# Sums over even and odd experts in two buffers by accumulating DMAs, in a metaformer block with eight experts

## The chip, the cores and the metric

One core of one Trainium2 chip runs the whole program. The metric is device time in microseconds (us) of one execution: lower is better. Traces come from one profiled execution, whose own time stands beside its span below.

## The reference

`x` is (32, 16, 16, 64): 32 images of 256 tokens with 64 channels. A convolution-like mixer is added to `x`, and then a mixture of experts is added to the result. Cut to what matters here:

```python
x = x + conv(ln_c(x))            # projection, softplus steps, B^T (V * dA), C @ KV, layernorm, W_out
t = to_tokens(x)                 # 8192 tokens of 64 channels
f = ln_t(t)
top_w, top_i = top_k(f @ Wg + bg, 2)
w = sum(one_hot(top_i, 8) * softmax(top_w)[..., None], axis=1)      # gates
for e in range(8):
    h = gelu(f @ W1[e] + b1[e])                                     # 64 -> 256
    out = out + w[:, e:e+1] * (h @ W2[e] + b2[e])                   # 256 -> 64
t = t + out
```

All eight experts are computed for every token; the gates of six of them are zero for each token. The change concerns the sum over `e` in the last loop.

## The kernel before

The 32 images are worked in `GROUPS` = 8 groups of four images (1024 tokens). Every engine has its own program, written out by hand, and engines wait for each other through semaphores (`wait_ge`, `then_inc`). After a fill, each engine runs eight turns. Turn g computes the experts of group g and, beside them, the mixer and the gates of later groups: in turn g the gates of group a = g + 1, the mixer of b = g + 2 and c = g + 3, and the input normalization of d = g + 4, as far as these groups exist. A turn has eight phases p. In each, TensorE makes the first products of expert p (line 879), ScalarE their gelu (line 609), and TensorE the second products of expert p - 2 (line 893).

`weigh(g, e)` on VectorE (line 1370) adds the bias to one expert's second product, multiplies by the gates that a DMA has spread over the partitions (`gb`), and writes a tile `wy[e % 4]` of 128 x 512 float32. GpSimd sums these tiles in order into one buffer `acc`: `add_expert` (line 287) runs seven times a group, the first as `acc = wy[0] + wy[1]`, and each waits for the one before. The sums of a group are spread over its own turn and the next: for p of 5 and up, expert p - 4 of group g; for p of 0 to 3, expert p + 4 of group g - 1. In phase 5 of the next turn TensorE transposes the sum (`flip_sum`, line 929), and only then may GpSimd begin `acc` anew for the group in work. VectorE then adds x (`add_x`, line 1379) and SyncE stores the result. In the last turn the last two experts are added by VectorE.

Between the sums, GpSimd's queue holds, in the order of a turn: `finish_mix(a)` (lines 413, 420, 424), `scales(a)` (line 408), `scales_in(d)` (line 387), `low_half(d)` (line 392) and `add_bw(d)` (line 400). `low_half(d)` in phase 7 makes the second half of `us`, which TensorE's `transposes(d)` (line 735) takes at the end of phase 7.

The gates of group a are made in turn g = a - 1. `top_two` finds the two best experts, ScalarE's `tanh_of` their weights, `gate_weights` (lines 1353 to 1360) makes the table `wd`, and TensorE's `flip_gates` (line 919) transposes it, in phase 6 of a turn, or for group 1 in phase 0 of turn 1. The first turn (g = 0) has an order of its own on VectorE, `first_turn`: in its phase 7 it has `top_two(1)`, then `scale_v(3)` (lines 1247 and 1254, two passes over 128 x 1024), then `gate_weights(1)`.

Of the kernel before, what the change touches and what calls it, by code (L numbers as in the profile page):

```python
# [7 lines left out]
ALU = mybir.AluOpType  # L8
# [34 lines left out]
def build(nc, x, W_in, dt_bias, A_log, D_param, ln_gamma, ln_beta, W_out, Wg, bg, W1, b1, W2, b2, out):  # L43
    ctx = ExitStack()
    with ctx:
# [9 lines left out]
        def bank(i):  # L55
# [102 lines left out]
        h32 = [sb(f"h32_{i}", [P, GT]) for i in range(BUFS)]  # L158
        gb = [sb(f"gb{i}", [P, HALF]) for i in range(EXPERTS)]
        wy = [sb(f"wy{i}", [P, HALF]) for i in range(WBUFS)]  # L160
        acc = sb("acc", [P, HALF])
        out_s = sb("out_s", [P, TILES, C])
        gates_dram = nc.dram_tensor("gates_dram", [GROUPS, TILES * EXPERTS, P], F32, kind="Internal").ap()

# [16 lines left out]
            om_ready x1_ready stats2_ready mdiff2_ready m22_ready msum2_ready mq2_ready veps2_ready  # L181
            rstd2_ready xc2_ready xf_ready xs_hi xs_ready xt_psum xt_sbuf logits_psum lg_ready top_ready
            idx_ready gap_ready tanh_ready gates_ready hot_ready hw_ready wd_ready
            wdt_psum wdt_sbuf gates_stored z_psum h_ready mm2_done wy_ready acc_added
            flipped out_ready out_done""".split()
        S = {n: sem(n) for n in names}
        gb_loaded = [sem(f"gb_loaded{e}") for e in range(EXPERTS)]
# [82 lines left out]

            return IMAGES * (g - 1) + b

        def added(g, e):

            return (EXPERTS - 1) * g + e

        def add_expert(eng, g, e):

            eng.wait_ge(S["wy_ready"], EXPERTS * g + e + 1)
            if e == 1:  # L280
                if g > 0:
                    eng.wait_ge(S["flipped"], g)
                first = wy[0]
            else:
                eng.wait_ge(S["acc_added"], added(g, e - 1))
                first = acc
            eng.tensor_tensor(acc[:, :], first[:, :], wy[e % WBUFS][:, :], ALU.add).then_inc(S["acc_added"], 1)  # L287

        N_CONV, N_FFN = 16 * 7, 16 * 4

# [75 lines left out]
        @block.gpsimd  # L366
        def _(pool):
            pool.memset(wc_pad[:, :, :], 0.0).then_inc(wc_zero, 1)
            pool.memset(ident[:, :], 0.0).then_inc(ident_zero, 1)
            pool.memset(ones[:, :], 1.0).then_inc(consts, 1)  # L370
            pool.memset(mean_w[:, :], 1.0 / D_INNER).then_inc(consts, 1)
            pool.memset(neg_half[:, :], -0.5).then_inc(consts, 1)
            pool.memset(kvt[:, :], 0.0).then_inc(consts, 1)
            pool.memset(wg_hi[:, :], 0.0).then_inc(consts, 1)
            pool.memset(wg_lo[:, :], 0.0).then_inc(consts, 1)
            for e in range(EXPERTS):
                pool.memset(iota8[:, e:e + 1], float(e)).then_inc(consts, 1)
            pool.wait_ge(ident_zero, 1)
            pool.affine_select(out=ident[:, :], in_=ident[:, :], compare_op=ALU.not_equal, fill=1.0, base=0,
                               pattern=[[-1, P]], channel_multiplier=1).then_inc(ident_ready, 1)  # L380

            def scales_in(g):

                pool.wait_ge(S["veps_ready"], g + 1)
                if g > 0:
                    pool.wait_ge(S["u_ready"], g)
                pool.tensor_tensor(rstd[:, :], veps[:, :], neg_half[:, :], ALU.pow).then_inc(S["rstd_ready"], 1)  # L387

            def low_half(g):

                pool.wait_ge(S["us_hi"], g + 1)
                pool.tensor_tensor(us[:, :, C:2 * C], u[:, :, :], us[:, :, 0:C], ALU.subtract).then_inc(S["us_ready"], 1)

            def add_bw(g):

                if g == 0:
                    pool.wait_ge(prep_act, PREP_BW)
                pool.wait_ge(S["xc_ready"], g + 1)
                xg = group_of(x1, g, TILES * C).rearrange("p (t c) -> p t c", c=C)
                pool.tensor_tensor(xg, xg, bw[:, :].unsqueeze(1).to_broadcast([P, TILES, C]),  # L400
                                   ALU.add).then_inc(S["xbw_ready"], 1)

            def scales(g):

                pool.wait_ge(S["veps2_ready"], g + 1)
                if g > 0:
                    pool.wait_ge(S["xf_ready"], g)
                pool.tensor_tensor(rstd2[:, :], veps2[:, :], neg_half[:, :], ALU.pow).then_inc(S["rstd2_ready"], 1)  # L408

            def inner_scales(g):  # L410

                pool.wait_ge(S["veps_y_ready"], g + 1)
                pool.tensor_tensor(rstd_y[:, :], veps_y[:, :], neg_half[:, :], ALU.pow).then_inc(S["rstd_y_ready"], 1)  # L413

            def finish_mix(g):

                inner_scales(g)
                pool.wait_ge(S["rstd_y_ready"], g + 1)
                pool.wait_ge(S["o_copied"], copied(g, IMAGES))
                pool.tensor_tensor(om[:, :, :], o_s[:, :, :], over(rstd_y, C), ALU.mult).then_inc(S["om_ready"], 1)  # L420
                pool.wait_ge(S["om_ready"], g + 1)
                pool.wait_ge(S["xbw_ready"], g + 1)
                xg = group_of(x1, g, TILES * C)
                pool.tensor_tensor(xg, xg, flat(om), ALU.add).then_inc(S["x1_ready"], 1)  # L424

            pool.wait_ge(consts, 6 + EXPERTS)

            def fill():
                scales_in(0)
                scales_in(1)  # L430
                scales_in(2)
                add_bw(0)
                inner_scales(0)
                pool.wait_ge(S["x1_ready"], 1)
                add_bw(1)
                scales(0)
                scales_in(3)

            def turn(g):
                a, d = g + 1, g + 4  # L440
                for p in range(EXPERTS):
                    if p >= 5:
                        add_expert(pool, g, p - 4)
                    if p < 4 and g > 0:
                        add_expert(pool, g - 1, p + 4)
                    if p == 0 and has(a):
                        finish_mix(a)
                        if g == 0:
                            add_bw(2)
                    if p == 1 and has(a):  # L450
                        scales(a)
                    if p == 5 and g == 0:
                        add_bw(3)
                    if p == 5 and has(d):
                        scales_in(d)
                    if p == 7 and has(d):
                        low_half(d)
                        add_bw(d)
                if g == GROUPS - 1:
                    for e in range(4, EXPERTS - LATE):  # L460
                        add_expert(pool, g, e)

            fill()
            turns(turn)
# [255 lines left out]
        def _(pe):  # L720
# [199 lines left out]

            def flip_sum(g):

                pe.wait_ge(S["acc_added"], added(g, EXPERTS - 1))
                if g < GROUPS - 2:
                    pe.wait_ge(S["lg_ready"], g + 3)
                else:
                    pe.wait_ge(S["wdt_sbuf"], GROUPS)
                for q in range(TILES // 2):
                    ins = pe.transpose(sum_p[:, q * P:(q + 1) * P], acc[:, q * P:(q + 1) * P], ident[:, :])  # L929
                ins.then_inc(S["flipped"], 1)  # L930

            def last_second_product():
# [13 lines left out]
            def last_flip_sum():  # L946

                for part in range(2):
                    pe.wait_ge(S["acc_added"], added(GROUPS - 1, EXPERTS - 1) + part)
                    if part == 0:  # L950
                        pe.wait_ge(S["out_ready"], GROUPS - 1)
                    for q in range(2):
                        ins = pe.transpose(last_sum[part][:, q * P:(q + 1) * P],
                                           acc[:, part * CHUNK + q * P:part * CHUNK + (q + 1) * P], ident[:, :])
                    ins.then_inc(S["flipped"], 1)

            pe.wait_ge(ident16_ready, 1)
# [133 lines left out]
        def _(dve):  # L1091
# [270 lines left out]
            def weigh(g, e):  # L1362

                dve.wait_ge(S["mm2_done"], EXPERTS * g + e + 1)
                dve.wait_ge(gb_loaded[e], 32 * (g + 1))
                if e >= WBUFS:
                    dve.wait_ge(S["acc_added"], added(g, max(e - WBUFS, 1)))
                elif g > 0:
                    dve.wait_ge(S["acc_added"], added(g - 1, e + EXPERTS - WBUFS))
                dve.scalar_tensor_tensor(out=wy[e % WBUFS][:, :], in0=y_p[e % 2], scalar=b2_c[:, e:e + 1], in1=gb[e][:, :],  # L1370
                                         op0=ALU.add, op1=ALU.mult).then_inc(S["wy_ready"], 1)

            def add_x(g):
# [10 lines left out]
            def weigh_last(part):  # L1384
# [2 lines left out]
                cols = slice(part * CHUNK, (part + 1) * CHUNK)  # L1387
                dve.wait_ge(S["mm2_done"], EXPERTS * GROUPS + part)
                dve.wait_ge(gb_loaded[e], 32 * GROUPS)
                dve.wait_ge(S["acc_added"], added(g, e - WBUFS))  # L1390
                dve.scalar_tensor_tensor(out=wy[e % WBUFS][:, cols], in0=last_y[part][:, 0:CHUNK], scalar=b2_c[:, e:e + 1],
                                         in1=gb[e][:, cols], op0=ALU.add, op1=ALU.mult).then_inc(S["wy_ready"], 1)

            def add_last(part):
# [1 line left out]
                g, e = GROUPS - 1, EXPERTS - 1  # L1396
                cols = slice(part * CHUNK, (part + 1) * CHUNK)
                dve.wait_ge(S["wy_ready"], EXPERTS * GROUPS + part)
                dve.wait_ge(S["acc_added"], added(g, e - 1) + part)
                dve.tensor_tensor(acc[:, cols], acc[:, cols], wy[e % WBUFS][:, cols],  # L1400
                                  ALU.add).then_inc(S["acc_added"], 1)

            def add_last_x(part):
# [57 lines left out]
            def first_turn():  # L1461
# [3 lines left out]
                for p in range(2, EXPERTS):  # L1465
# [18 lines left out]
                        scale_in(4)  # L1484
                    if p == 7:
                        top_two(1)
                        scale_v(3)
                        gate_weights(1)

            def turn(g):  # L1490
                a, b, c, d = g + 1, g + 2, g + 3, g + 4
# [79 lines left out]
```

## Time and profile before

| | us |
|---|---|
| median of three runs | 315.44 (315.16 to 315.48) |
| profiled execution | 314.11 |
| its span, first to last instruction | 312.3 |

| engine | busy, us | share of the span |
|---|---|---|
| TensorE, matmuls (PE) | 288.9 | 92% |
| TensorE, weight loads (PEld) | 127.9 | 41% |
| VectorE (DVE) | 224.9 | 72% |
| ScalarE (ACT) | 213.5 | 68% |
| GpSimd (POOL) | 151.4 | 48% |

The sums on line 287 are 54 instructions on GpSimd with 75.3 us together, half of what GpSimd does. TensorE's mean granted clock is 0.989 of full speed. Matmuls are pipelined, so "busy" says that TensorE had work, not that it ran at its peak; idle time of an engine is worth something only where the engine that sets the end waits for it. DMA-issuing instructions don't count as busy.

### The profile page before, as it was taken

The numbers are of one execution on the slowest core, as the hardware profiler recorded it, in microseconds if no ns is written. First come the engines' busy times: TensorE is split into PE (matmuls) and PEld (weight loads), VectorE is DVE, ScalarE is ACT, GpSimd is POOL, SyncE is SP. The second block draws the span as 40 slices with busy tenths as digits, with TensorE's granted clock in tenths as the row PEclk, the third lists the DMA queues.
The fourth block names the chain that finished last, engine by engine and source line by source line (L and its number), as shares of the span: only waits on it lengthen the run. The fifth ranks groups of instructions, "written<-read, shape, count | busy, mean of one in ns | idle before, by whom it ended". The sixth has DMA issues, their size and how long they took to land.

```text
span 312.3 us, 6681 instructions
## 1 busy us (share of the span) xinstructions
PE 288.9 (92%) x2307; PEld 127.9 (41%) x2307; DVE 224.9 (72%) x720; ACT 213.5 (68%) x418; POOL 151.4 (48%) x125
## 2 busy tenths in 40 slices
PE   2987978999799999999999999999999999999995
PEld 2876843543243344343444334343434323323232
DVE  4997894799558896989699896787767465922135
ACT  1454597697479776977788777976667676556650
POOL 5242425737650498409970798137802681433061
PEclk9999799999799999999999999999999999999999
DMA  3990001820173127101630146012720173127111
GB/s 86 212 189 8 3 0 34 192 52 0 29 176 73 36 61 181 35 2 49 164 98 3 38 118 128 28 35 48 164 65 16 42 172 79 35 60 181 37 34 34
DMA packets 48065, 23.38 MB, mean 75 GB/s; under 512 B 6928, under 2 KB 47520, under 8 KB 48032
## 3 DMA queue, kind: packets, MB, share of 16 engines
q1 hardware_dynamic: 47152, 22.92, 30.9%
q8 instruction: 18, 0.29, 0.4%
q10 hardware_dynamic: 880, 0.05, 0.2%
q14 instruction: 15, 0.12, 0.1%
HBM read 20.59 MB, written 2.36 MB: 73 GB/s over the span
## 4 chain that ended last, share of the span: by engine, by line
PE 58%; DVE 8%; ACT 7%; issue 6%; POOL 2%; DVEq 0%; ACTq 0%; POOLq 0%
PE bank L893 28%; PE bank L879 20%; ACT h L609 4%; PE bank L848 2%; ACT L539 2%; PE bank L782 2%; DVE hw L1357 1%; DVE wd L1360 1%; PE bank L808 1%; PE bank L864 1%; PE bank L908 1%; PE bank L816 1%; ACT L543 1%; PE bank L929 1%; POOL rstd L408 1%
## 5 line engine op out<-in xcount | busy, mean ns | idle before, releaser
L609 ACT ACTIVATE h<-bank,b_c 128x1024 f32<-128x1024 f32 x128 | 136.2, 1113 | 40.3 <-PE bank L879 39.5
L893 PE MATMUL bank<-h,w_s 128*64 128x512 f32 x504 | 123.3, 611 | 0.0
L1370 DVE SCALAR_TENSOR_TENSOR wy<-bank,b_c,gb 128x512 f32<-128x512 f32 x63 | 46.8, 746 | 48.3 <-PE bank L893 48.2
L879 PE MATMUL bank<-xt,w_hi 64*128 64x512 f16 x512 | 76.9, 379 | 1.0 <-ACT h L609 0.7
L287 POOL TENSOR_TENSOR acc<-acc,wy 128x512 f32<-128x512 f32 x46 | 65.2, 1417 | 14.6 <-DVE wy L1370 12.0
L893 PEld LDWEIGHTS bank<-h,w_s 128*64 128x64 f32 x504 | 30.9, 137 | 52.4 <-issue 50.3
L287 POOL TENSOR_TENSOR acc<-wy 128x512 f32<-128x512 f32 x8 | 10.1, 1268 | 84.5 <-PE bank L929 83.0
L879 PE MATMUL bank<-xt,w_lo 64*128 64x512 f16 x256 | 48.6, 376 | 0.0
L879 PEld LDWEIGHTS bank<-xt,w_hi 64*128 64x128 f16 x512 | 19.4, 94 | 42.2 <-ACT h L609 18.7
L1097 DVE BATCH_NORM_STATS2 st<-x 128x6 f32<-128x64 f32 x128 | 17.7, 212 | 16.9 <-POOL x L424 13.2
L387 POOL TENSOR_TENSOR rstd<-veps,neg_half 128x8 f32<-128x8 f32 x8 | 14.2, 1773 | 23.1 <-DVE veps L1111 22.0
L413 POOL TENSOR_TENSOR rstd_y<-veps_y,neg_half 128x8 f32<-128x8 f32 x8 | 13.2, 1645 | 21.2 <-DVE veps_y L1314 20.9
L962 PE MATMUL bank<-ident 128*128 128x128 f16 x199 | 15.5, 244 | 5.6 <-DVE ident L1150 5.6
L575 ACT ACTIVATE sq<-bank 128x128 f32<-128x128 f32 x64 | 17.2, 282 | 2.3 <-PE bank L848 2.0
L879 PEld LDWEIGHTS bank<-xt,w_lo 64*128 64x128 f16 x256 | 12.5, 94 | 15.1
L408 POOL TENSOR_TENSOR rstd<-veps,neg_half 128x8 f32<-128x8 f32 x8 | 14.0, 1749 | 6.6 <-DVE veps L1111 6.6
L523 ACT ACTIVATE v<-bank 128x384 f32<-128x384 f32 (+1 forms) x24 | 11.0, 461 | 9.0 <-PE bank L782 9.0
L962 PEld LDWEIGHTS bank<-ident 128*128 128x128 f16 x199 | 14.4, 113 | 6.1 <-DVE ident L1150 5.6
L848 PE MATMUL bank<-rg,ut 128*128 128x192 bf16 x64 | 13.1, 250 | 3.8 <-DVE lg L1328 1.5
L513 ACT COPY ut<-bank 128x1024 f16<-128x1024 f16 x8 | 8.1, 1014 | 11.5 <-PE bank L735 11.5
L400 POOL TENSOR_TENSOR x<-x,bw 128x512 f32<-128x512 f32 x8 | 13.1, 1638 | 1.7 <-DVE x L1307 1.7
L575 ACT ACTIVATION_READ_ACCUMULATOR sq<-bank 128x1 f32 x64 | 13.7, 214 | 0.0
(138 smaller groups left out, 420.2 us busy)
## 6 DMA issues: line engine op xcount, KB each, us to landing
gb<-gates_dram SPq DMA_DIRECT2D x128, 128.0 KB, 4.8
out_dram<-out_s SPq DMA_DIRECT2D x7, 256.0 KB, 2.3
w<-in_L_ffn_W_dram SPq DMA_DIRECT2D x2, 512.0 KB, 6.0
x<-in_x_dram SPq DMA_DIRECT2D x2, 256.0 KB, 3.1
x<-in_x_dram SPq DMA_DIRECT2D x1, 512.0 KB, 3.9
w_s<-in_L_ffn_W_dram SPq DMA_DIRECT2D x1, 512.0 KB, 7.8
gates_dram<-wdt SPq DMA_DIRECT2D x8, 32.0 KB, 1.8
out_dram<-out_s SPq DMA_DIRECT2D x2, 128.0 KB, 1.8
```

Of the source, the lines that this page charges most:

```text
L287: eng.tensor_tensor(acc[:, :], first[:, :], wy[e % WBUFS][:, :], ALU.add).then_inc(S["acc_added"], 1)
L387: pool.tensor_tensor(rstd[:, :], veps[:, :], neg_half[:, :], ALU.pow).then_inc(S["rstd_ready"], 1)
L408: pool.tensor_tensor(rstd2[:, :], veps2[:, :], neg_half[:, :], ALU.pow).then_inc(S["rstd2_ready"], 1)
L413: pool.tensor_tensor(rstd_y[:, :], veps_y[:, :], neg_half[:, :], ALU.pow).then_inc(S["rstd_y_ready"], 1)
L575: ins = act.activation(sq[:, j, :], yo_p(g, b)[:, j * RG:j * RG + D_INNER], ACT.Square, accum_out=ssq[:, t:t + 1])
L609: act.activation(h32[c % BUFS][:, :], z_p[c % 2][:, :], ACT.Gelu, bias=b1_c[:, c:c + 1], scale=1.0 / WSCALE).then_inc(S["h_ready"], 1)
L848: ins = pe.matmul(yo_p(g, b)[:, j * RG:(j + 1) * RG], ut[g % 3][:, t * P:(t + 1) * P], w[:, b * RG:(b + 1) * RG], start=(j == 0 and w is r ...
L879: ins = pe.matmul(z_p[c % 2][:, k * HALF:(k + 1) * HALF], w[rows, c * P:(c + 1) * P], xt[g % 2][rows, part * HALF:(part + 1) * HALF], star ...
L893: ins = pe.matmul(y_p[e % 2][k * C:(k + 1) * C, :], w2_s[:, c, :], h32[c % BUFS][:, k * HALF:(k + 1) * HALF], start=(c == HALVES * e), sto ...
L962: pe.matmul(to[:, 0:P], ident16[:, :], ident16[:, :], start=True, stop=True)
L1097: ins = dve.bn_stats(s[:, t, :], src[:, t * C:(t + 1) * C])
L1370: dve.scalar_tensor_tensor(out=wy[e % WBUFS][:, :], in0=y_p[e % 2], scalar=b2_c[:, e:e + 1], in1=gb[e][:, :], op0=ALU.add, op1=ALU.mult).t ...
```

## The change

For groups 0 to 6, the results of experts 0 and 1 are weighted straight into two buffers, and those of the others are added to them by DMAs that add to their target, issued from GpSimd: experts 2, 4, 6 to the even buffer, 3, 5, 7 to the odd one. Each DMA waits for the one before it on the same buffer. GpSimd then adds the odd buffer to the even one (`merge_sums`, in phase 4 of the next turn), and `flip_sum` waits for that. There are two such pairs of buffers, for even and odd groups, so the first results of a group no longer wait for `flip_sum` of the group before. GpSimd's queue has the DMAs of experts 5, 6 and 7 of the group before in phases 0 to 2, behind `finish_mix`, and those of experts 2, 3 and 4 of the group in work in phases 5 to 7; in phase 7 the DMA stands ahead of `low_half`. Group 7 is summed by GpSimd as before, into one buffer, a phase earlier. VectorE's `weigh` waits for the DMA that read its tile before. In the first turn, `gate_weights(1)` comes ahead of `scale_v(3)`.

```diff
-        acc = sb("acc", [P, HALF])
+        acc = [[sb(f"acc{i}{k}", [P, HALF]) for k in range(2)] for i in range(2)]
...
+        by_dma = ("even_by_dma", "odd_by_dma")
+        def wait_dma(eng, g, e):
+            eng.wait_ge(S[by_dma[e % 2]], 16 * (3 * g + e // 2))
+        def add_by_dma(pool, g, e):
+            pool.wait_ge(S["wy_ready"], EXPERTS * g + e + 1)
+            if e > 3 or g > 0:
+                wait_dma(pool, g, e - 2)
+            pool.dma_start(acc[g % 2][e % 2][:, :], wy[e % WBUFS][:, :], accum_op=ALU.add).then_inc(
+                S[by_dma[e % 2]], 16)
+        def merge_sums(pool, g):
+            wait_dma(pool, g, EXPERTS - 2)
+            wait_dma(pool, g, EXPERTS - 1)
+            pool.tensor_tensor(acc[g % 2][0][:, :], acc[g % 2][0][:, :], acc[g % 2][1][:, :],
+                               ALU.add).then_inc(S["sums_merged"], 1)
         def add_expert(eng, g, e):
             eng.wait_ge(S["wy_ready"], EXPERTS * g + e + 1)
-            if e == 1:
-                if g > 0:
-                    eng.wait_ge(S["flipped"], g)
-                first = wy[0]
-            else:
-                eng.wait_ge(S["acc_added"], added(g, e - 1))
-                first = acc
-            eng.tensor_tensor(acc[:, :], first[:, :], wy[e % WBUFS][:, :], ALU.add).then_inc(S["acc_added"], 1)
+            if e > 1:
+                eng.wait_ge(S["acc_added"], e - 1)
+            eng.tensor_tensor(acc[g % 2][0][:, :], acc[g % 2][0][:, :], wy[e % WBUFS][:, :],
+                              ALU.add).then_inc(S["acc_added"], 1)
...
             def turn(g):                                   # GpSimd
                 a, d = g + 1, g + 4
                 for p in range(EXPERTS):
-                    if p >= 5:
-                        add_expert(pool, g, p - 4)
-                    if p < 4 and g > 0:
-                        add_expert(pool, g - 1, p + 4)
                     if p == 0 and has(a):
                         finish_mix(a)
                         if g == 0:
                             add_bw(2)
+                    if p < 3 and g > 0:
+                        add_by_dma(pool, g - 1, p + 5)
+                    if p == 4 and g > 0:
+                        merge_sums(pool, g - 1)
                     if p == 1 and has(a):
                         scales(a)
                     if p == 5 and g == 0:
                         add_bw(3)
                     if p == 5 and has(d):
                         scales_in(d)
+                    if p >= 5 and g < GROUPS - 1:
+                        add_by_dma(pool, g, p - 3)
+                    if p >= 4 and g == GROUPS - 1:
+                        add_expert(pool, g, p - 3)
                     if p == 7 and has(d):
                         low_half(d)
                         add_bw(d)
...
             def flip_sum(g):
-                pe.wait_ge(S["acc_added"], added(g, EXPERTS - 1))
+                pe.wait_ge(S["sums_merged"], g + 1)
...
             def weigh(g, e):
-                if e >= WBUFS:
-                    dve.wait_ge(S["acc_added"], added(g, max(e - WBUFS, 1)))
-                elif g > 0:
-                    dve.wait_ge(S["acc_added"], added(g - 1, e + EXPERTS - WBUFS))
-                dve.scalar_tensor_tensor(out=wy[e % WBUFS][:, :], in0=y_p[e % 2], scalar=b2_c[:, e:e + 1], in1=gb[e][:, :],
+                if e == 0 and g > 1:
+                    dve.wait_ge(S["flipped"], g - 1)
+                if g == GROUPS - 1 and 0 < e < WBUFS:
+                    wait_dma(dve, g - 1, e + WBUFS)
+                elif g == GROUPS - 1 and e > WBUFS:
+                    dve.wait_ge(S["acc_added"], e - WBUFS)
+                elif g > 0 and e in (2, 3):
+                    wait_dma(dve, g - 1, e + WBUFS)
+                elif g < GROUPS - 1 and e > WBUFS + 1:
+                    wait_dma(dve, g, e - WBUFS)
+                direct = e < (2 if g < GROUPS - 1 else 1)
+                to = acc[g % 2][e] if direct else wy[e % WBUFS]
+                dve.scalar_tensor_tensor(out=to[:, :], in0=y_p[e % 2], scalar=b2_c[:, e:e + 1], in1=gb[e][:, :],
...
                     if p == 7:                             # VectorE, first_turn
                         top_two(1)
+                        gate_weights(1)
                         scale_v(3)
-                        gate_weights(1)
```

## Rows read from the trace of the kernel before

**Rows 1.** Busy time by stretch: its length, then PE, PEld, DVE, ACT, POOL, clock, DMA.
```profile
75.00:86.70 11.70, 9.70 (x85) 3.93 (x81) 7.62 (x41) 6.50 (x12) 6.51 (x6) 0.85 0.12 27
154.40:188.20 33.80, 33.55 (x265) 13.54 (x263) 29.10 (x87) 26.84 (x53) 20.81 (x15) 1.00 0.28 74
...
80.00:84.10 4.10, 4.10 (x16) 1.26 (x17) 0.64 (x1) 0.87 (x3) 3.90 (x3) 0.58 0.06 16
```
**Rows 2.** Waits over the whole span: who waited for whom: us, times, longest us.
```profile
PE bank L919 <- DVE wd L1360: 6.1, 5, 2.0
```
**Rows 3.** Timeline of TensorE, end of the first turn: start, duration, what [idle before].
```profile
75.92 0.62 PE L735 MATMUL bank<-ident,us 128*128 128x128 f16 x8
...
79.94 0.30 PE L919 MATMUL bank<-ident,wd 128*64 128x128 f32 x1 [2.00 <-DVE wd L1360]
...
80.70 3.45 PE L893 MATMUL bank<-h,w_s 128*64 128x512 f32 x8
```
**Rows 4.** Timeline of VectorE and ScalarE in the same stretch.
```profile
76.53 1.22 DVE L1247 TENSOR_TENSOR v<-v,da 128x1024 f32<-128x1024 f32 x1
77.78 1.23 DVE L1254 TENSOR_TENSOR v_lo<-v 128x1024 f16<-128x1024 f32 x1
...
79.66 0.23 DVE L1360 TENSOR_TENSOR wd<-hw 128x64 f32<-128x64 f32 x1
...
75.52 0.21 ACT L594 ACTIVATE half_tanh<-gap 128x8 f32<-128x8 f32 x1
```
**Rows 5.** Timelines of GpSimd, VectorE and TensorE in turn 4; the last row: turn 6.
```profile
209.12 2.67 POOL L287 TENSOR_TENSOR acc<-acc,wy 128x512 f32<-128x512 f32 x2
...
209.18 1.29 DVE L1357 TENSOR_TENSOR hw<-hot,gate 128x64 f32<-128x64 f32 x1
...
210.65 1.23 DVE L1360 TENSOR_TENSOR wd<-hw 128x64 f32<-128x64 f32 x1
...
211.93 0.30 PE L919 MATMUL bank<-ident,wd 128*64 128x128 f32 x1 [0.66 <-DVE wd L1360]
...
273.82 0.30 PE L919 MATMUL bank<-ident,wd 128*64 128x128 f32 x1 [1.10 <-DVE wd L1360]
```
**Rows 6.** Timelines, first turn and turn 3; then two lines' times (ns min/median/max, starts).
```profile
67.77 1.65 POOL L387 TENSOR_TENSOR rstd<-veps,neg_half 128x8 f32<-128x8 f32 x1 [5.31 <-DVE veps L1111]
...
180.02 1.16 POOL L392 TENSOR_TENSOR us<-u,us 128x512 f16<-128x512 f32 x1 [0.36 <-DVE us L1195]
181.15 2.25 POOL L400 TENSOR_TENSOR x<-x,bw 128x512 f32<-128x512 f32 x1
...
179.87 0.74 DVE L1370 SCALAR_TENSOR_TENSOR wy<-bank,b_c,gb 128x512 f32<-128x512 f32 x1
...
175.49 1.94 PE L893 MATMUL bank<-h,w_s 128*64 128x512 f32 x8
...
181.30 0.62 PE L735 MATMUL bank<-ident,us 128*128 128x128 f16 x8
...
L1126 DVE TENSOR_TENSOR u<-xc,rstd x8: 680/1174/1660, 7.9 to 176.9; 128x512 f32<-128x512 f32 x8
...
L1195 DVE CAST us<-u x8: 426/900/1386, 8.7 to 178.6; 128x512 f16<-128x512 f32 x8
```
**Rows 7.** DMA issues: a timeline row of SyncE, then the page's: KB, us to landing.
```profile
177.98 0.49 SPq L332 DMA_DIRECT2D gates_dram<-wdt  x1
...
out_dram<-out_s SPq DMA_DIRECT2D x7, 256.0 KB, 2.3
...
x<-in_x_dram SPq DMA_DIRECT2D x1, 512.0 KB, 3.9
w_s<-in_L_ffn_W_dram SPq DMA_DIRECT2D x1, 512.0 KB, 7.8
```
**Rows 8.** Timelines in turn 3: weighting of group 2's last expert, transposition of its sum.
```profile
158.26 0.75 DVE L1370 SCALAR_TENSOR_TENSOR wy<-bank,b_c,gb 128x512 f32<-128x512 f32 x1
...
173.06 0.66 PE L929 MATMUL bank<-ident,acc 128*128 128x128 f32 x4
```

More of the change, by code:

```diff
@@ L183, in build @@
             idx_ready gap_ready tanh_ready gates_ready hot_ready hw_ready wd_ready
-            wdt_psum wdt_sbuf gates_stored z_psum h_ready mm2_done wy_ready acc_added
+            wdt_psum wdt_sbuf gates_stored z_psum h_ready mm2_done wy_ready acc_added even_by_dma odd_by_dma sums_merged
             flipped out_ready out_done""".split()
@@ L271, in copied @@
             return IMAGES * (g - 1) + b
-        def added(g, e):
-            return (EXPERTS - 1) * g + e
+        by_dma = ("even_by_dma", "odd_by_dma")
[12 more added lines that the diff above has]
+                               ALU.add).then_inc(S["sums_merged"], 1)
         def add_expert(eng, g, e):
             eng.wait_ge(S["wy_ready"], EXPERTS * g + e + 1)
-            if e == 1:
-                if g > 0:
-                    eng.wait_ge(S["flipped"], g)
-                first = wy[0]
-            else:
-                eng.wait_ge(S["acc_added"], added(g, e - 1))
-                first = acc
-            eng.tensor_tensor(acc[:, :], first[:, :], wy[e % WBUFS][:, :], ALU.add).then_inc(S["acc_added"], 1)
+            if e > 1:
+                eng.wait_ge(S["acc_added"], e - 1)
+            eng.tensor_tensor(acc[g % 2][0][:, :], acc[g % 2][0][:, :], wy[e % WBUFS][:, :],
+                              ALU.add).then_inc(S["acc_added"], 1)
         N_CONV, N_FFN = 16 * 7, 16 * 4
@@ L459, in turn @@
                 if g == GROUPS - 1:
-                    for e in range(4, EXPERTS - LATE):
+                    for e in range(5, EXPERTS - LATE):
                         add_expert(pool, g, e)
@@ L928, in flip_sum @@
                 for q in range(TILES // 2):
-                    ins = pe.transpose(sum_p[:, q * P:(q + 1) * P], acc[:, q * P:(q + 1) * P], ident[:, :])
+                    ins = pe.transpose(sum_p[:, q * P:(q + 1) * P], acc[g % 2][0][:, q * P:(q + 1) * P], ident[:, :])
                 ins.then_inc(S["flipped"], 1)
@@ L948, in last_flip_sum @@
                 for part in range(2):
-                    pe.wait_ge(S["acc_added"], added(GROUPS - 1, EXPERTS - 1) + part)
+                    pe.wait_ge(S["acc_added"], EXPERTS - 1 + part)
                     if part == 0:
@@ L953, in last_flip_sum @@
                         ins = pe.transpose(last_sum[part][:, q * P:(q + 1) * P],
-                                           acc[:, part * CHUNK + q * P:part * CHUNK + (q + 1) * P], ident[:, :])
+                                           acc[(GROUPS - 1) % 2][0][:, part * CHUNK + q * P:part * CHUNK + (q + 1) * P], ident[:, :])
                     ins.then_inc(S["flipped"], 1)
@@ L1389, in weigh_last @@
                 dve.wait_ge(gb_loaded[e], 32 * GROUPS)
-                dve.wait_ge(S["acc_added"], added(g, e - WBUFS))
+                dve.wait_ge(S["acc_added"], e - WBUFS)
                 dve.scalar_tensor_tensor(out=wy[e % WBUFS][:, cols], in0=last_y[part][:, 0:CHUNK], scalar=b2_c[:, e:e + 1],
@@ L1398, in add_last @@
                 dve.wait_ge(S["wy_ready"], EXPERTS * GROUPS + part)
-                dve.wait_ge(S["acc_added"], added(g, e - 1) + part)
-                dve.tensor_tensor(acc[:, cols], acc[:, cols], wy[e % WBUFS][:, cols],
+                dve.wait_ge(S["acc_added"], e - 1 + part)
+                dve.tensor_tensor(acc[g % 2][0][:, cols], acc[g % 2][0][:, cols], wy[e % WBUFS][:, cols],
                                   ALU.add).then_inc(S["acc_added"], 1)
```

## The prediction

> **What bounds the kernel now.** I read the page first, then busy time by stage, the waits of TensorE, and the timelines of the places that the waits name. TensorE is the bound. In a full turn (one group of four images) it is busy 33.55 of 33.80 us, the other engines far less [rows 1]. So an edit pays only where TensorE stands idle, and it costs wherever it makes TensorE wait. The list of TensorE's waits has one large entry: the transposition of the gates (`flip_gates`) waits for VectorE's `wd`, 6.1 us in five instances [rows 2]. Four of them lie where the diff reaches.
>
> The first is at the end of the first turn. TensorE stands 2.00 us at line 919, and then the eight products of one expert take 3.45 us [rows 3] where they take 1.94 us elsewhere [rows 6]. In that stretch the granted clock was 0.58, a mixture of the 1.2 and 2.4 GHz levels, and in turn 3 it was 1.00 [rows 1]. The stop is thus paid twice: 2.00 us of idle and 3.45 - 1.94 = 1.51 us of slow clock behind it, 3.51 us.
>
> The other three are in turns 4, 5 and 6. After GpSimd has been let go by `flip_sum`, its sums run at 209.12 for 2.67 us, two of them back to back. VectorE's `hw` and `wd`, small products that want the gates, take 1.29 and 1.23 us just then [rows 5], where `wd` takes 0.23 us with GpSimd idle [rows 4]. `wd` ends at 211.88, as the second sum ends at 211.79: VectorE is held until GpSimd is through. TensorE idles 0.66 us for it in turn 4, the like in turn 5, and 1.10 us in turn 6 [rows 5]: 2.42 us.
>
> **The change part by part.**
>
> *Gates ahead of scaling v, first turn.* Nothing is added. VectorE's two passes of `scale_v(3)` run at 76.53 and 77.78 for 1.22 and 1.23 us, and `wd` only ends at 79.89; the tanh that the gates need was done at 75.73 [rows 4]. With the order turned, `wd` ends some 2.45 us earlier, at 77.4. TensorE gets to the transposition at 79.94 - 2.00 = 77.94 [rows 3]. So the wait of 2.00 us goes, and with it, I take it, the slow clock. What is moved back is `scale_v(3)`, to an end near 79.9. It is used a whole expert's work later by `kv_of(3)`, so it costs nothing. Gain 3.51 us; 2.00 if the clock falls anyway.
>
> *GpSimd's sums in turns 0 to 6.* Seven sums a group go; six accumulating DMAs and one sum (`merge_sums`) come. The first result of each half is weighted straight into its buffer. GpSimd's own time is no bound (20.81 of 33.80 us in turn 3 [rows 1]), so the saving there is worth nothing by itself. What counts is that no sum is run while `hw` and `wd` of turns 4 to 6 are made: at that point GpSimd then only issues one DMA, for expert 3. Without the hold `wd` would end about 1.06 + 1.00 us earlier (1.29 - 0.23 and 1.23 - 0.23), more than the longest of the three stops, so all 2.42 us go. Gain 2.42 us. If an issue holds VectorE as a sum does, there is one of them where two sums were, so I still take the 2.42; at worst half of it stays.
>
> *The added chain: DMA, merge, `flip_sum`.* Weights of the last expert end at 159.01, `flip_sum` begins at 173.06 [rows 8], 14.05 us later. Between them must go one DMA and one merge. A sum takes 1.34 us (2.67 for two [rows 5]). A 256 KB store lands in 2.3 us, a 512 KB load of x in 3.9 and the slowest 512 KB load in 7.8 [rows 7]; an accumulating DMA of 256 KB reads its source and its target, so 3.9 is nearest, and I keep 2.3 and 7.8 as the ends. Even 7.8 + 1.34 and 2.25 for the issue leave 2.7 us. Hidden. VectorE's new waits, for DMAs issued most of a turn or two experts earlier, have as much room.
>
> *What is queued behind the DMAs on GpSimd.* This is the only place where the change can cost. `low_half(g + 4)` now stands behind the DMA of expert 4, which waits for that expert's weighting and for the DMA of expert 2 to land. TensorE's `transposes(g + 4)` waits for it, and it was nearly late before: in turn 3 it ended at 181.18 and TensorE took it at 181.30 [rows 6].
>
> Turns 1 to 3, by turn 3: expert 4's product ends at 175.49 + 1.94 = 177.43. VectorE came to weight it only at 179.87, because u and its cast before it were stretched to 1.65 and 1.39 us by GpSimd; free of it they take 0.68 and 0.43 [rows 6]. So 1.9 us come back, the weighting runs from about 177.9 to 178.6, the DMA is issued, and `low_half` takes 1.16 us. It is ready at 179.8 plus the issue time i. With i up to 1.5 us TensorE at 181.30 doesn't notice. But VectorE's scaling of v starts at 178.6, and its two passes and GpSimd hold each other alternately (GpSimd's addition at 181.15 takes 2.25 us beside them [rows 6], against 1.34 above). If GpSimd comes after the first pass has ended, it waits for the second: ready near 182.2, 0.9 us late, three times 2.7 us.
>
> The issue time i isn't in this trace. The nearest rows are SyncE's issue of 0.49 us [rows 7] and GpSimd's slowest instruction on such a tile, 2.25 us [rows 6]. I take about 1 us, near to the shorter, since no data pass through GpSimd. Then i is inside the first pass and costs 0; bounds 0 and 2.7 us.
>
> The Trainium skill (DMA: Bandwidth & Descriptors, Specifications) gives about 1 us to the first byte on GpSimd's path; by it the sum is the same.
>
> First turn: GpSimd's queue is free at 67.77 + 1.65 = 69.42 [rows 6]. It issues experts 2 and 3, waits for 2 to land (69.42 + 3.9 = 73.3), issues 4 (74.3) and runs `low_half` until 75.5. TensorE comes for it at 75.92 [rows 3]. Cost 0 with 0.4 us to spare. With i = 2.25 and a landing of up to twice that it would be 77.3, 1.4 us late; a landing of 7.8 us makes 80.6, 4.7 us late.
>
> *Sum.* -2.00 - 1.51 - 2.42 + 0 = -5.93 us. The profiled execution took 314.11 us, with a span of 312.3, so it becomes 308.2. The median shown, 315.44, lies 1.33 above the profiled one; taken from the median, 309.5 us.
>
> **The rivals.**
>
> *Late `low_half` (A).* An issue of over 1.2 us puts GpSimd behind VectorE's second pass in turns 1 to 3: -5.93 + 2.7 = -3.2, 312.2 us. With a slow landing in the first turn, another 1.4: 313.6. For it: slack of 0.12 us in the rows before. Against: VectorE regains 1.9 us there.
>
> *VectorE starves the issue (B).* In the rows a GpSimd instruction waits for VectorE's running pass (2.25 for 1.34 us). If the issue is held like that, the DMA of expert 4 waits for both passes of v: ready at 178.6 + 2.45 + 1.0 + 1.16 = 183.2, 1.9 us late, 5.7 in three turns: -5.93 + 5.7, 315.2 us. For it: the passes start as the DMA may. Against: what holds GpSimd in these rows are sums that read two tiles.
>
> The Trainium skill (SBUF — State Buffer, SBUF: two separate sides) has such a rule that speaks against this change: VectorE's two-port modes keep GpSimd from writing its DMA descriptors. It adds (Who interferes with whom) that a `tensor_tensor` takes only the read side; by that B would not come with the passes of v. The held gates and sums of the trace agree with the lock itself; no run here shows an issue.
>
> *The issue itself is slow (C), the other sign.* Each issue occupies GpSimd for i; in the first turn three stand ahead of `low_half`. With i = 3 it is ready at 69.42 + 9 + 1.16 = 79.6, TensorE idles 3.7 instead of 2.0 us and the slow clock returns: +1.7. In turns 1 to 3 it is ready at 178.6 + 3 + 1.16 = 182.8, 1.5 us late each, +4.4. With -2.42 that is +3.7, 319.1 us. Counted so, per turn i - 1.54 and in the first turn 3i - 7.3, with 2.42 on the other side, it decides from i = 2.4 us, just over the slowest GpSimd row.
>
> *The DMAs don't relieve VectorE (D).* If the issue for expert 3 holds the gates of turns 4 to 6 as long as two sums did, only the first turn's 3.51 us are won: 311.9 us.
>
> **How the numbers follow.** The sum: chance 0.48, 308.6 to 310.6. A: 0.19, to 313.6. D: 0.06. B: 0.07. C: 0.16, with its milder forms between 316.1 and 320. A gain beyond 308.6, from small waits of TensorE that I left alone: 0.04. I predict 309.5. The range 308.6 to 314.6 takes in the sum, A and D, and leaves B, C and the gain beyond. About 0.2% (0.6 us) is what a measurement here can tell from no change. Faster: the sum, A, D, the gain beyond and a little of B, 0.78; same: most of B, 0.06; slower: C, 0.16.
>
> **What would show it.** Right: in the first turn no wait at line 919, the granted clock at 1.00 between 78 and 84 us; `hw` and `wd` at some 0.2 us in turns 4 to 6, with no wait of TensorE for `wd`; turns 1 to 3 still 33.8 us long; `flip_sum` not waiting for `merge_sums`. Wrong: a wait of `transposes` for `low_half` (line 392) of 0.9 us a turn is A, over 1.5 us with short issues B, with issues of over 2 us on GpSimd C; `wd` still over 1 us in turns 4 to 6 is D. A clock that stays low in the first turn with no stop before it would take back 1.51 us.

## The result, and the profile after

| | before | after |
|---|---|---|
| median, us | 315.30 (314.31 to 315.48, 4 runs) | 309.88 (309.68 to 310.32, 4 runs) |
| ratio, 95% interval | | 0.9836 (0.9813 to 0.9860) |
| profiled execution, us | 314.11 | 309.89 |
| its span, us | 312.3 | 308.1 |
| GpSimd busy, us | 151.4 | 126.3 |
| VectorE busy, us | 224.9 | 200.2 |

The change is 1.6% faster, 0.4 us above the forecast of 309.5 and inside the range. Lines have moved in the new kernel: first products are line 896, second products 910, `transposes` 752, `flip_gates` 936, `flip_sum` 946, `kv_of` 825, the accumulating DMAs 284, `merge_sums` 291, `low_half` 405, `add_bw` 413, the gates 1356 (`gap`) to 1377 (`wd`), `scale_v` 1264 and 1271.

Busy time by stretch in the kernel after (length, then PE, PEld, DVE, ACT, POOL, granted clock, DMA share, GB/s), to be held against [rows 1]: the end of the first turn, and turn 3.

```profile
75.00:86.70 11.70, 10.57 (x95) 4.43 (x93) 8.55 (x30) 8.16 (x14) 6.58 (x7) 1.00 0.24 44
153.30:187.14 33.84, 33.59 (x267) 13.56 (x265) 24.92 (x88) 26.91 (x53) 16.33 (x15) 1.00 0.57 117
```

Turn 3 is as full as before and as long. The granted clock at the end of the first turn is 1.00 (2.4 GHz) all through, where it was 0.85 with a stretch of 0.58. But in those 11.70 us TensorE still lacks 1.13 us. The list of TensorE's waits, against [rows 2], and TensorE's timeline in the first turn, against [rows 3]:

```profile
PE bank L936 <- DVE wd L1377: 2.9, 2, 1.8
```
```profile
76.84 0.62 PE L752 MATMUL bank<-ident,us 128*128 128x128 f16 x8
...
79.99 0.30 PE L936 MATMUL bank<-ident,wd 128*64 128x128 f32 x1 [1.13 <-DVE wd L1377]
...
80.62 1.94 PE L910 MATMUL bank<-h,w_s 128*64 128x512 f32 x8
```

Of the five waits for `wd` two are left: one in the fill, which the change doesn't touch, and 1.13 us in the first turn. Behind it the eight products take 1.94 us, not 3.45. What held `wd` shows on the timelines of VectorE and GpSimd in that place (against [rows 4] and [rows 6]):

```profile
74.69 2.88 DVE L1356 TENSOR_TENSOR gap<-top 128x8 f32<-128x8 f32 x1
...
69.68 1.95 POOL L284 DMA_DIRECT2D acc<-wy  x2
74.26 0.85 POOL L284 DMA_DIRECT2D acc<-wy  x1 [2.63 <-DMA acc<-wy]
74.82 1.48 POOL L405 TENSOR_TENSOR us<-u,us 128x512 f16<-128x512 f32 x1
75.94 1.58 POOL L413 TENSOR_TENSOR x<-x,bw 128x512 f32<-128x512 f32 x1
```

A difference of 128 x 8 numbers, the first step from the two best logits to the gates, takes 2.88 us. It begins at 74.69 and ends at 77.57, as `add_bw` ends at 77.52. GpSimd runs `low_half` and `add_bw` there because it had idled 2.63 us for the DMA of expert 2 to land before it could issue that of expert 4.

In turn 4 the gates are free of GpSimd: VectorE's, GpSimd's and TensorE's timelines, against [rows 5]. In turns 5 and 6 too `hw` takes 0.23 and 0.22 us.

```profile
207.15 0.23 DVE L1374 TENSOR_TENSOR hw<-hot,gate 128x64 f32<-128x64 f32 x1
...
207.55 0.22 DVE L1377 TENSOR_TENSOR wd<-hw 128x64 f32<-128x64 f32 x1
...
206.48 0.85 POOL L284 DMA_DIRECT2D acc<-wy  x1 [3.33 <-DVE wy L1395]
...
209.61 0.30 PE L936 MATMUL bank<-ident,wd 128*64 128x128 f32 x1
```

The accumulating DMAs: their group on the page, what they were waited for, and their summary by line (issue time in ns, us to landing).

```profile
POOL acc L291 <- DMA acc<-wy: 34.3, 7, 5.8
...
L284 POOL DMA_DIRECT2D acc<-wy x42: 850/907/1186, 69.7 to 280.8; - x42
...
DMA to landing us min/median/max: 3.3/5.2/8.7
```

GpSimd waits 34.3 us in all before its seven merges, and nobody waits for the merges: `flip_sum` has no wait in TensorE's list. In turn 3 it is transposed at 171.47, and the merge ended at 165.12 (163.83 + 1.29).

**Where the time went.** Three points that every version shares cut the execution into parts: `transposes` of the first turn, `kv_of(3)` behind it, and the last second products. From the chain of waits (start, duration), the last two of these points, before, then after:

```profile
86.05 0.69 PE bank L808 x24
...
302.26 3.61 PE bank L893 x16
```
```profile
84.46 0.69 PE bank L825 x24
...
298.04 3.61 PE bank L910 x16
```

`transposes` began at 75.92 [rows 3] and at 76.84. So the first turn's stretch was 10.13 us and is 7.62, and the rest was 216.21 and is 213.58. The gains are 2.51 and 2.63 us, 5.14 together. `transposes` itself came 0.92 us later than before. The same happened where the code up to it is that of before (76.93 us with the new order alone, below), and with one and the same kernel, run twice, it began at 76.82 and at 75.74. The granted clock between 30 and 38 us was 0.79 before and 0.57 after, and 0.58 to 1.00 in the profiles of the other versions. So the part ahead of `transposes` scatters by over 1 us from one execution to the next, and the experiments are compared by these two stretches as well as by medians.

### The profile page after: what moved, and what is told of

The parts are those of the page before. It is cut to its first block, busy times and chain, and to the rows that moved or that the text cites. A ratio compares the mean times of both kernels' runs of the same rounds, so it can differ in the third digit from the quotient of the medians.

```text
span 308.1 us, 6679 instructions
## 1 busy us (share of the span) xinstructions
PE 288.8 (94%) x2307; PEld 130.0 (42%) x2307; DVE 200.2 (65%) x720; ACT 213.5 (69%) x418; POOL 126.3 (41%) x125
## 4 chain that ended last, share of the span: by engine, by line
PE 67%; ACT 9%; issue 5%; DVE 5%; ACTq 0%; DVEq 0%
PE bank L910 31%; PE bank L896 23%; ACT h L626 5%; PE bank L865 3%; PE bank L799 2%; ACT L556 2%; PE bank L946 1%; PE bank L881 1%; ACT L560 1%; PE bank L825 1%; PE bank L925 1%; PE bank L833 1%; DVE gap L1356 1%; DVE idx L1358 1%; PE bank L936 1%
## 5 line engine op out<-in xcount | busy, mean ns | idle before, releaser
L910 PE MATMUL bank<-h,w_s 128*64 128x512 f32 x504 | 121.8, 605 | 0.0
L1395 DVE SCALAR_TENSOR_TENSOR wy<-bank,b_c,gb 128x512 f32<-128x512 f32 x48 | 35.8, 748 | 60.8 <-PE bank L910 57.7
L284 POOL DMA_DIRECT2D acc<-wy x42 | 37.3, 936 | 74.1 <-DVE wy L1395 49.7
L291 POOL TENSOR_TENSOR acc<-acc 128x512 f32<-128x512 f32 x7 | 8.9, 1267 | 34.3 <-DMA acc<-wy 34.3
L1395 DVE SCALAR_TENSOR_TENSOR acc<-bank,b_c,gb 128x512 f32<-128x512 f32 x15 | 11.2, 747 | 6.9 <-PE bank L910 6.9
L1271 DVE TENSOR_TENSOR v_lo<-v 128x1024 f16<-128x1024 f32 x6 | 14.1, 2354 | 0.2
```

What stands on the lines that cost most here:

```text
L284: pool.dma_start(acc[g % 2][e % 2][:, :], wy[e % WBUFS][:, :], accum_op=ALU.add).then_inc(S[by_dma[e % 2]], 16)
L910: ins = pe.matmul(y_p[e % 2][k * C:(k + 1) * C, :], w2_s[:, c, :], h32[c % BUFS][:, k * HALF:(k + 1) * HALF], start=(c == HALVES * e), sto ...
L1271: dve.tensor_tensor(v_lo[:, :], v[g % 2][:, :], v_hi[g % 2], ALU.subtract).then_inc(S["vs_ready"], 1)
L1395: dve.scalar_tensor_tensor(out=to[:, :], in0=y_p[e % 2], scalar=b2_c[:, e:e + 1], in1=gb[e][:, :], op0=ALU.add, op1=ALU.mult).then_inc(S[" ...
```

## The experiments

Before was timed again beside them: median 315.09 us for the first four, 314.19 for the others.

**The old order of the first turn, with the new sums.**

```diff
                     if p == 7:                             # VectorE, first_turn
                         top_two(1)
-                        gate_weights(1)
                         scale_v(3)
+                        gate_weights(1)
```

> The change with VectorE's old order in the first turn: scaling v ahead of the gates again. Theory G (the whole gain lies at the gates): the two passes of 1.22 and 1.23 us come between again, TensorE's wait for wd in the first turn grows from 1.13 to about 3.6 us, 312.3 us; if a stop of that length brings the slow clock back, another 1.5, 313.9 us. Theory L (what pays is the load taken off VectorE, 224.9 to 200.2 us busy, and off GpSimd): the order is worth little, 309.9 to 310.5 us.

Measured: 313.53 us (312.15 to 315.68), ratio 0.9967 (0.9940 to 0.9994). From `transposes` to `kv_of(3)` 10.74 us, the rest 213.58. TensorE's timeline:

```profile
80.56 0.30 PE L936 MATMUL bank<-ident,wd 128*64 128x128 f32 x1 [2.56 <-DVE wd L1377]
...
81.19 3.63 PE L910 MATMUL bank<-h,w_s 128*64 128x512 f32 x8
```

The new sums alone win the whole 2.63 us of turns 4 to 6 and lose 0.61 us in the first turn: VectorE is held there here too (`hot`, 2.10 us for a pair that takes 0.36), and the stop grows from the 2.00 us of before to 2.56 us, not to the 3.6 that were expected. The slow clock is back behind it.

**The new order alone, in the kernel before.**

> The kernel before with the new order of the first turn alone; all sums stay on GpSimd, in one buffer. Theory G: no wait for wd in the first turn and no slow clock after it, 3.5 us off 315.3: 311.8 us; if the slow clock is not tied to the stop, only 2.0: 313.3 us. The waits of 0.66, 0.66 and 1.10 us in turns 4 to 6 stay. Theory L: 315 us.

Measured: 311.48 us (311.32 to 311.99), ratio 0.9897 (0.9861 to 0.9933). The stretches: 6.42 and 216.23 us. TensorE's waits, and its timeline in the first turn:

```profile
PE bank L919 <- DVE wd L1360: 4.2, 4, 1.8
```
```profile
78.88 0.30 PE L919 MATMUL bank<-ident,wd 128*64 128x128 f32 x1
```

The reordering alone takes away stop and slow clock (the eight products behind it take 1.94 us): 10.13 - 6.42 = 3.71 us, where 3.51 were predicted. The sums leave 1.20 of it on the table (7.62 against 6.42). The three stops of turns 4 to 6 are there as before.

**`low_half` and `add_bw` ahead of the DMA of expert 4.** The change, with one move in phase 7, run twice (the second time beside the last three versions).

```diff
+                    if p == 7 and has(d):
+                        low_half(d)
+                        add_bw(d)
                     if p >= 5 and g < GROUPS - 1:
                         add_by_dma(pool, g, p - 3)
...
-                    if p == 7 and has(d):
-                        low_half(d)
-                        add_bw(d)
```

> The change with low_half and add_bw ahead of the DMA of expert 4 in phase 7. Theory H (the rest of the first turn's wait, 1.13 us, comes from the DMA of expert 4, whose wait pushes low_half and add_bw onto VectorE's gap, which was held 2.88 us): gap takes some 0.2 us, no wait for wd, 308.8 us. Rival: gap is held by something else, or the gates then meet the DMA: 309.9 us. A later DMA of expert 4 (by some 2.6 us) has nobody who waits for it under both.

> The change with low_half and add_bw ahead of the DMA of expert 4, once more, beside the version without DMAs. Theory G2: the two agree within 0.5 us, both near 309. If DMAs free more than the gates, this one is faster by a microsecond or more.

Measured: 308.80 us (307.68 to 309.10), ratio 0.9800 (0.9769 to 0.9830); again, 307.89 (307.58 to 308.87), ratio 0.9806 (0.9777 to 0.9835). The stretches: 6.42 and 213.57 us, in both. VectorE, GpSimd and TensorE in the first turn:

```profile
74.66 0.17 DVE L1356 TENSOR_TENSOR gap<-top 128x8 f32<-128x8 f32 x1
...
71.12 1.68 POOL L405 TENSOR_TENSOR us<-u,us 128x512 f16<-128x512 f32 x1
...
73.67 1.18 POOL L284 DMA_DIRECT2D acc<-wy  x1
...
78.77 0.30 PE L936 MATMUL bank<-ident,wd 128*64 128x128 f32 x1
```

`gap` takes 0.17 us instead of 2.88, beside the issue of the same DMA. So it was not the issue by itself that held VectorE in the first turn; `gap` was held where the two operations stood right behind the issue, at the time to which the wait for a landing had pushed them. The DMA of expert 4 came no later for the move, as had been expected, but 0.59 us earlier (73.67): the two operations fit into the wait for the landing. One thing stays open: the hold sets in a little ahead of the recorded start of `low_half`, while the issue still runs, by 0.13 us in the change (74.69 against 74.82) and by 0.44 us in the version with idle sums below (75.12 against 75.56; `gap` took 3.17 us). By the stretches this version is 1.20 us faster than the change, and so is the one without DMAs below.

**Sums put back at the gates.** Three sums per turn that serve nothing, in turns 4 to 6, begun by `flip_sum` as the old ones were.

```diff
+                    if p == 5 and g in (4, 5, 6):
+                        pool.wait_ge(S["flipped"], g)
...
+                        for n in range(3):
...
+                            pool.tensor_tensor(spare[:, :], w1_2[:, 0:HALF], w1_2[:, HALF:GT],
+                                               ALU.add).then_inc(S["spare_done"], 1)
```

> The change with three idle sums of the old size (two constant tiles into a spare one) on GpSimd in turns 4, 5 and 6, begun by flip_sum as the old ones were. Theory G: hw and wd are held for over 1 us each again, TensorE waits 0.7, 0.7 and 1.1 us for wd, 2.4 us more: 312.3 us. Theory L or another source of the gain in turns 4 to 6 (the double buffer, the DMAs): 309.9 us.

Measured: 312.11 us (311.26 to 312.97), ratio 0.9904 (0.9867 to 0.9942), against 0.9836 without them: 2.1 us of 315. The stretches: 7.91 and 215.93 us. TensorE's timeline in turns 4 and 6 (turn 5 again has 0.58), and VectorE and GpSimd in turn 4:

```profile
210.98 0.30 PE L945 MATMUL bank<-ident,wd 128*64 128x128 f32 x1 [0.58 <-DVE wd L1386]
...
272.68 0.30 PE L945 MATMUL bank<-ident,wd 128*64 128x128 f32 x1 [1.00 <-DVE wd L1386]
...
208.29 1.25 DVE L1383 TENSOR_TENSOR hw<-hot,gate 128x64 f32<-128x64 f32 x1
...
206.79 4.05 POOL L478 TENSOR_TENSOR spare<-w 128x512 f32<-128x512 f32 x3 [2.92 <-PE bank L955]
```

The three stops are back with 0.58 + 0.58 + 1.00 = 2.16 us, where there were 2.42, and the stretch is 2.35 us longer than the 213.58 of the change. It is GpSimd's sums at that time that make them.

**Two buffers without DMAs.** The kernel before with the new order and a second `acc` for odd groups; all sums stay with GpSimd.

```diff
-        acc = sb("acc", [P, HALF])
+        acc = [sb(f"acc{i}", [P, HALF]) for i in range(2)]
...
             if e == 1:
-                if g > 0:
-                    eng.wait_ge(S["flipped"], g)
+                if g > 1:
+                    eng.wait_ge(S["flipped"], g - 1)
```

> The kernel before with two changes only: the new order of the first turn, and two buffers for the sums, by even and odd groups, so that the first sum of a group doesn't wait for flip_sum of the group before. All sums stay on GpSimd, no DMA adds. Theory G2 (in turns 4 to 6 it matters only that sums don't bunch up behind flip_sum; one sum between an expert's weights and the gates leaves room): the sums of experts 1 and 2 are done before the gates, one of 1.27 us holds them, wd ends near 209.8 where TensorE comes at 211.2: no wait, 309.1 us, as good as with DMAs. Theory D (only taking the sums off GpSimd frees the gates): the waits of 0.66, 0.66 and 1.10 us stay in part, 310.5 to 311.5 us.

Measured: 308.92 us (307.75 to 309.24), ratio 0.9814 (0.9786 to 0.9842). The stretches: 6.42 and 213.58 us. What GpSimd's sums waited for, in the summary of line 287 of the kernel before and of this one, and VectorE and GpSimd at the gates of turn 4 here:

```profile
  PE bank L929: 83.0, 7
  DVE wy L1370: 13.5, 9
```
```profile
  DVE wy L1370: 80.2, 30
```
```profile
206.81 0.22 DVE L1357 TENSOR_TENSOR hw<-hot,gate 128x64 f32<-128x64 f32 x1
...
205.34 1.27 POOL L287 TENSOR_TENSOR acc<-acc,wy 128x512 f32<-128x512 f32 x1 [2.92 <-DVE wy L1370]
...
209.64 2.18 POOL L287 TENSOR_TENSOR acc<-acc,wy 128x512 f32<-128x512 f32 x1 [3.03 <-DVE wy L1370]
```

All that the changed kernel gains, and the 1.20 us that it loses, is had without a single accumulating DMA. In the kernel before, the sums of a new group waited 83.0 us in seven places for `flip_sum` to read `acc`, and then ran in a row, across the gates. With a second buffer each sum runs when its tile is weighted, at 205.34 and 209.64, and the gates of 206.8 to 207.4 lie between. No sum holds them, where one had been expected to. The median is 1.03 us above the second one of the version with `low_half` first (307.89), where at most 0.5 us had been expected. But the times of both versions fall partly near 307.8 and partly near 309, the stretches agree within 0.01 us, and of the 1.39 us between the two profiled executions 1.38 lie ahead of `transposes` (77.12 and 75.74).

**Each DMA in two halves.** The change, with every accumulating DMA cut into two of 256 columns.

```diff
+            for k in range(2):
+                cols = slice(k * CHUNK, (k + 1) * CHUNK)
-            pool.dma_start(acc[g % 2][e % 2][:, :], wy[e % WBUFS][:, :], accum_op=ALU.add).then_inc(
+                pool.dma_start(acc[g % 2][e % 2][:, cols], wy[e % WBUFS][:, cols], accum_op=ALU.add).then_inc(
```

> The change with every accumulating DMA split into two of half the columns, so that GpSimd issues twice as many. An issue took 0.85 to 0.91 us. If it is a fixed cost, an expert costs 1.8 us: in turns 1 to 3 low_half then falls behind VectorE's second pass and comes 0.5 us late each (rival A of the prediction), and 1.2 us late in the first turn: 311.4 to 312.6 us. If it goes with the bytes, 309.9 us, and no wait of transposes.

Measured: 311.16 us (311.01 to 311.58), ratio 0.9894 (0.9862 to 0.9926). The stretches: 8.10 and 214.20 us. The DMAs by line, then GpSimd, VectorE and TensorE in turn 2:

```profile
L286 POOL DMA_DIRECT2D acc<-wy x84: 850/1178/1883, 70.1 to 283.6; - x84
```
```profile
144.34 1.75 POOL L286 DMA_DIRECT2D acc<-wy  x2 [2.55 <-DVE wy L1397]
145.44 1.84 POOL L407 TENSOR_TENSOR us<-u,us 128x512 f16<-128x512 f32 x1
...
145.21 4.38 DVE L1273 TENSOR_TENSOR v_lo<-v 128x1024 f16<-128x1024 f32 x1
...
147.34 0.62 PE L754 MATMUL bank<-ident,us 128*128 128x128 f16 x8
```

Half the bytes cost no less to issue (850 ns at least). With 1.75 us of issue ahead of it, `low_half` ends at 147.28, and `transposes` starts 0.21 us late in each of turns 1 to 3: they last 34.05 us, not 33.84. That is the wait of rival A at a quarter of its price, and less than the 0.5 us expected. In the first turn `transposes` starts late by as much, which the 8.10 us don't hold, and the stop behind it is 1.61 us. The median lies 0.24 us below the expected 311.4.

**One chain of seven DMAs a group, no merge.** Every DMA waits for the one before it.

```diff
-            if e > 3 or g > 0:
-                wait_dma(pool, g, e - 2)
-            pool.dma_start(acc[g % 2][e % 2][:, :], wy[e % WBUFS][:, :], accum_op=ALU.add).then_inc(
-                S[by_dma[e % 2]], 16)
+            if e > 1 or g > 0:
+                wait_dma(pool, g, e - 1)
+            pool.dma_start(acc[g % 2][0][:, :], wy[e % WBUFS][:, :], accum_op=ALU.add).then_inc(
+                S["even_by_dma"], 16)
```

> The change with one chain of seven accumulating DMAs a group in place of two chains of three and a merge, each waiting for the one before, experts 1 to 3 in phases 5 to 7 and 4 to 7 in phases 0 to 3. A DMA lands 5.2 us after its issue (3.3 to 8.7). In the first turn low_half stands behind the third of the chain: with 5.2 us each it ends near 82, and TensorE comes at 76.8: about 5 us late, 314 to 316.5 us with the slow clock; with 3.3 us each 1.9 us late, 311.8 us. In the later turns the chain ends about when flip_sum comes; every microsecond that it is late costs one, seven times.

Measured: 334.52 us (333.13 to 336.28), ratio 1.0648 (1.0602 to 1.0694), far beyond what was expected. GpSimd's waits, the DMAs by line, the engines' shares of the chain that ended last, and GpSimd's timeline:

```profile
POOL acc L282 <- DMA acc<-wy: 134.1, 38, 6.5
...
L282 POOL DMA_DIRECT2D acc<-wy x49: 850/859/1042, 68.9 to 311.2; - x49
...
DMA to landing us min/median/max: 3.2/3.6/6.9
...
DMA 49%; POOL 13%; issue 9%; PE 6%; DVE 2%; POOLq 0%; DVEq 0%
...
109.44 0.91 POOL L282 DMA_DIRECT2D acc<-wy  x1 [2.81 <-DMA acc<-wy]
113.36 0.85 POOL L282 DMA_DIRECT2D acc<-wy  x1 [3.01 <-DMA acc<-wy]
```

The expectation left out that each landing is waited for in GpSimd's own queue, where it holds all other work too. Consecutive issues stand 3.9 us apart in these rows (113.36 - 109.44), seven make 27 us, and the DMAs issued at 97.13 and 104.09 took 6.4 and 4.8 us. With the rest of GpSimd's turn that comes to more than 33.8 us: `rstd_y` stands in the chain at 120.55, 156.34 and 192.38, so two turns lasted 35.8 and 36.0. The bound moves from TensorE (67% of the chain after the change) to the DMAs' landing, and `transposes` waits for `low_half` up to 3.5 us. In the change GpSimd waits less for landings: 24.4 us in eight waits before its issues and 34.3 in seven before its merges, against 134.1 in 38 here.

## Why the prediction came out as it did

**The first turn: the place was right, 1.00 us was missed.** "In the first turn no wait at line 919" failed: 2.51 of 3.51 us came. The step that failed is the one on "what is queued behind the DMAs on GpSimd", first turn, "cost 0 with 0.4 us to spare". Its timing held roughly: the DMA of expert 4 was issued at 74.26 (forecast 73.3, as GpSimd came 0.3 us later and this issue 4.6 us, not 3.9, behind that of expert 2), and `transposes` was indeed not late: `low_half` ended at 76.30, 0.54 us ahead of it. But only TensorE was asked who waits for the delayed `low_half`. The delay also moved `low_half` and `add_bw`, 2.7 us of operations that read two tiles (74.82 to 77.52), so far back that the first step of the gates met both of them. In the kernel before it met `add_bw` alone:

```profile
73.81 1.28 POOL L400 TENSOR_TENSOR x<-x,bw 128x512 f32<-128x512 f32 x1
...
74.19 0.93 DVE L1339 TENSOR_TENSOR gap<-top 128x8 f32<-128x8 f32 x1
```

There `add_bw` ended at 75.09, 0.83 us ahead of `transposes`; in the change it ended 0.68 us behind its start. The reordered kernel alone shows the full price of the old order, 3.71 us; moving `low_half` ahead of the DMA gives all of it back. That the slow clock goes with the stop was right: it was not paid behind 1.13 us. `scale_v(3)`, moved back, ended at 82.34 (81.11 + 1.23), ahead of `kv_of(3)` at 84.39.

**Turns 4 to 6: right, for a wider reason.** 2.63 us against 2.42 forecast, and none of the three stops is left. The idle sums brought 2.16 us of stops back, which shows the cause. What the prediction credited to the DMAs, though, the second buffer does alone. The prediction had named `flip_sum` as what lets GpSimd go; the row for it, 83.0 us of waiting in the summary of line 287, was there to be read.

**The issue: right.** Estimated at 1 us, measured at 0.91 (0.85 to 1.19). With that C is out, which needed 2.4 us. D is out: the issue at 206.48 still runs when `hw` begins, and `hw` takes 0.23 us. B is out: at 176.93 in turn 3 the DMA of expert 4 was issued in 0.85 us beside the first pass of v (176.55 to 177.77).

The Trainium skill (SBUF — State Buffer, Who interferes with whom) infers that a `tensor_tensor` takes only the read side of the pair of ports that VectorE shares with GpSimd, and that writing DMA descriptors needs the write side. This trace agrees, with that 0.85 us.

**Turns 1 to 3: cost 0, as predicted, but not with the stated guard.** In turn 3 GpSimd and VectorE:

```profile
176.93 0.85 POOL L284 DMA_DIRECT2D acc<-wy  x1 [3.43 <-DVE wy L1395]
177.49 1.48 POOL L405 TENSOR_TENSOR us<-u,us 128x512 f16<-128x512 f32 x1
178.75 1.43 POOL L413 TENSOR_TENSOR x<-x,bw 128x512 f32<-128x512 f32 x1
...
176.55 1.22 DVE L1264 TENSOR_TENSOR v<-v,da 128x1024 f32<-128x1024 f32 x1
177.80 3.48 DVE L1271 TENSOR_TENSOR v_lo<-v 128x1024 f16<-128x1024 f32 x1
```

`low_half` ends at 178.97, and `transposes` begins at 179.71: 0.74 us of slack. GpSimd got its turn before VectorE's second pass, and that pass waited through both operations, harmlessly. With 1.75 us of issue (the halves) `low_half` was recorded 0.23 us behind the start of the second pass and still ended first (147.28 against 149.59). So that wait costs what the delay exceeds the slack, 0.21 us a turn, not the 0.9 of a whole pass.

**The chain to `flip_sum`: hidden, as predicted.** The landing is 5.2 us in the middle (estimate 3.9, between 2.3 and 7.8); the longest, 8.7, lies above the upper end.

**The sum.** Forecast -5.93; the two stretches give -5.14: 1.00 less in the first turn, 0.21 more in turns 4 to 6. Those 0.21 are not the three stops alone: each stop costs about 0.07 us more than its idle time (1.13 us of idle lengthen the first turn's stretch by 1.20, and 2.42 in three stops the other by 2.63), which the forecast left out. That the median came within 0.4 us of the forecast is in part luck. By the stretches the forecast gain was 0.79 us too large; the medians, 315.30 and 309.88, lie 5.42 us apart, with the scatter ahead of `transposes` in them.

## What to carry to other kernels

When a step is moved later in one engine's queue, ask not only who consumes its result but which other engine's work it will now run beside: here a delay that no consumer felt cost 1.2 us through a 128 x 8 operation on VectorE. A read that holds a buffer delays the next writes and bunches them; giving the buffer a twin spread them again and brought all of the gain of turns 4 to 6 here, while the DMAs that came with it brought none. A wait for a landing belongs in a queue that has nothing else to do, or needs enough chains side by side.

## What the runs showed of the hardware

- VectorE's operation on two tiles, once held by GpSimd, was held through the next GpSimd operation too when that followed directly (`add_bw` behind `low_half`): 2.88 us for 0.17, 3.48 and 4.38 us for 1.22. Between two sums of which the second waits for the first it was held for one only: `hw` took 1.29 us beside sums of 2.67. Beside an accumulating DMA's issue with no such operation behind it, it was not held: `gap` 0.17 us, `hw` 0.23.
- An accumulating DMA of 256 KB from one tile to another in SBUF takes GpSimd 0.85 to 1.19 us to issue, and half as many bytes take no less. It landed in 3.6 us (median) with one in flight, in 5.2 with two chains.
- After stops of 2.00 and 2.56 us TensorE's next eight products took 3.45 and 3.63 us; after stops of 1.13, 1.42 (with the idle sums) and 1.61 us (with the halves), in the same place, 1.94.
